# First attention: scores taken a second time with keys on the partitions, and the row maximum added as a third product

## What was changed

The first scores (queries on partitions) serve the maxima alone. VectorE splits the four heads' negated maxima into a high and a low part, spread over each head's strip; TensorE turns that small tile and ScalarE copies it back. A second set of scores is formed with keys on the partitions, from the high keys, the low keys, and a matrix with ones in two rows of each strip against the turned maxima. One ScalarE instruction per unit takes the exponential of 1,024 columns straight into the layout that the product with the values reads. PSUM pairs rotate among three, and the first scores are issued between the key and value projections. Outside the stage, r1's sums of absolute values go from VectorE to ScalarE behind a0, `weight_means` and the first ternary roundings go from f1 to b0, later ones to f3 and r1, four mask exponentials go from f3 to b0, and the two weight copies (`w1_high`, `w3_high`) move one place later each.

```diff
-        row_neg = sb("row_neg", [P, 2 * TILES, 2, TT])
+        row_neg = sb("row_neg", [P, TILES, QUADS, TT])
+        first_rows, picked = sb("first_rows", [P, 1]), sb("picked", [P, P], F32R)
...
+        neg_rows, neg_parts = ret_high, ret_low[:].rearrange("p o (t i h a) -> p o t i h a", t=TT, i=QUADS, h=2)
...
+        PAIRS = (SE[:, 0:2, :], XYP[:], SE[:, 2:4, :])
+        QK_BANKS = {"a0": ((XB, YB), (SE[:, 2, :], SE[:, 3, :])), "r1": ((SE[:, 0, :], SE[:, 2, :]), (SE[:, 1, :], SE[:, 3, :]))}
...
+            act.dma_start(first_rows[:], T["first_rows"]).then_inc(sem["low_in"], 16)
...
             heads_high("a0")
+            act.wait_ge(*sem.at("low_in", 32))
+            copy(picked[:], ones[:], "picked", scale=first_rows[:, 0:1])
             act.wait_ge(*sem.at("a0_v", 1))
             act.wait_ge(*sem.at("v_ones", 1))
             copy(v_ones[:, :, :, 0:DIM], O1[:].rearrange("p (t h d) -> p t h d", t=TT, h=HEADS), "a0_v_out")
-            def exp(n):
...
+            def neg_turned(o):
+                act.wait_ge(*sem.at("a0_negT", o + 1))
+                copy(neg_rows[:, o, :], O0[:, 0:S], "a0_neg_rows")
+            def exp(n, pair):
+                act.wait_ge(*sem.at("a0_scoresT", n + 1))
+                act.activation(probs[:, n // 2, 2 * (n % 2):2 * (n % 2) + 2].rearrange("p i k t -> p i (k t)"), PAIRS[pair], ACT.Exp).then_inc(sem["a0_exp"], 1)
...
-            units = 2 * TILES
-            exp(0)
-            for n in range(units):
-                if n + 1 < units:
-                    exp(n + 1)
-                probs_turned(n)
-                if n >= 2 and n % 2 == 0:
-                    out_of(n // 2 - 1)
+                copy(attT[:, c, :], (O0, XB)[c][:, 0:S], "a0_attT_out")
+            neg_turned(0)
+            exp(0, 1)
+            exp(1, 2)
+            neg_turned(1)
+            exp(2, 2)
+            exp(3, 0)
+            out_of(0)
+            neg_turned(2)
+            exp(4, 0)
+            exp(5, 1)
+            out_of(1)
+            neg_turned(3)
+            exp(6, 2)
+            exp(7, 0)
+            out_of(2)
+            out_of(3)
             att_turned(0)
-            out_of(TILES - 1)
             att_turned(1)
             x_turned("f1")
+            act.wait_ge(*sem.at("r1_in", 16 * 7))
+            for j, n in enumerate("qkvo"):
+                w = joined(r1_raw[n][:])
+                act.activation(big[:, 4096 + 1024 * j:4096 + 1024 * j + w.shape[-1]], w, ACT.Abs, scale=0.5 if n in "qk" else 1.0, accum_out=abs_sum[:, j:j + 1]).then_inc(sem["abs_sum"], 1)
             act.wait_ge(*sem.at("lam_sum", 1))
             act.activation(lam_exp[:], lam_sum[:], ACT.Exp).then_inc(sem["lam_exp"], 1)
-            act.wait_ge(*sem.at("w1_in", 16))
-            copy(joined(up_high["w1"][:]), joined(up_raw["w1"][:]), "w1_high")
             mask_exps(range(0, 4))
...
             act.wait_ge(*sem.at("b0_in", 16 * 8))
             for c in range(CT):
                 act.activation(wq[:, c, :], SE[:, 2, c * S:(c + 1) * S], ACT.Identity, bias=bq[:, c:c + 1]).then_inc(sem["b0_q_out"], 1)
-            act.wait_ge(*sem.at("w3_in", 16))
-            copy(joined(up_high["w3"][:]), joined(up_raw["w3"][:]), "w3_high")
+            act.wait_ge(*sem.at("w1_in", 16))
+            copy(joined(up_high["w1"][:]), joined(up_raw["w1"][:]), "w1_high")
             for c in range(CT):
...
             for c in range(CT):
...
+            act.wait_ge(*sem.at("w3_in", 16))
+            copy(joined(up_high["w3"][:]), joined(up_raw["w3"][:]), "w3_high")
...
             x_turned("a0")
-            dve.wait_ge(*sem.at("low_in", 16))
-            heads_low("a0")
-            def maximum(n):
+            dve.wait_ge(*sem.at("low_in", 32))
+            def maximum(n, pair):
                 dve.wait_ge(*sem.at("a0_scores", n + 1))
...
-            def probs_turned(n):
...
+                dve.wait_ge(*sem.at("a0_neg", 2 * o + 2))
+                wide = row_neg[:, o].rearrange("p i (t a) -> p t i a", a=1).to_broadcast([P, TT, QUADS, DIM])
+                dve.tensor_copy(neg_parts[:, o, :, :, 0], wide).then_inc(sem["a0_neg_high"], 1)
+                dve.wait_ge(*sem.at("a0_neg_high", o + 1))
+                dve.tensor_tensor(neg_parts[:, o, :, :, 1], wide, neg_parts[:, o, :, :, 0].bitcast(F32), ALU.subtract).then_inc(sem["a0_neg_parts"], 1)
...
-            units = 2 * TILES
-            maximum(0)
-            maximum(1)
-            for n in range(units):
-                if n + 2 < units:
-                    maximum(n + 2)
...
-                    dve.wait_ge(*sem.at("f0_scaled", CT))
-                    divided(0)
-                if n == 3:
-                    dve.wait_ge(*sem.at("f0_sums", 1))
-                    dve.scalar_tensor_tensor(out=W["f0"][:], in0=O0[:, 0:C].rearrange("p (a c) -> p a c", a=1).to_broadcast([P, CT, C]), scalar=-1.0 / C,
-                                             in1=W["f0"][:], op0=ALU.mult, op1=ALU.add).then_inc(sem["f0_centred"], 1)
-            abs_sums("qk")
+            queries_low("a0", 0)
+            keys_low("a0", 0)
+            maximum(0, 0)
+            queries_low("a0", 1)
+            maximum(1, 1)
+            neg_split(0)
+            keys_low("a0", 1)
+            maximum(2, 2)
+            maximum(3, 0)
+            neg_split(1)
+            maximum(4, 0)
+            maximum(5, 1)
+            neg_split(2)
+            maximum(6, 1)
+            maximum(7, 2)
+            neg_split(3)
+            dve.wait_ge(*sem.at("f0_scaled", CT))
+            divided(0)
+            dve.wait_ge(*sem.at("f0_sums", 1))
+            dve.scalar_tensor_tensor(out=W["f0"][:], in0=XB[:, 0:C].rearrange("p (a c) -> p a c", a=1).to_broadcast([P, CT, C]), scalar=-1.0 / C,
+                                     in1=W["f0"][:], op0=ALU.mult, op1=ALU.add).then_inc(sem["f0_centred"], 1)
             divided(1)
-            abs_sums("vo")
-            dve.wait_ge(*sem.at("abs_sum", 4))
-            dve.tensor_scalar(abs_sum[:, 0:2], abs_sum[:, 0:2], 0.5, None, ALU.mult).then_inc(sem["abs_halved"], 1)
             residual("a0", OB, False)
             dve.wait_ge(*sem.at("a0_res", TT))
             raw_start("f1")
-            weight_means()
-            scale_ternary("q")
-            round_ternary("q")
+            dve.wait_ge(*sem.at("r1_in", 16 * 7))
             dve.tensor_tensor(norm_root[:, 0, :], normw[:], normw[:], ALU.mult).then_inc(sem["norm_sq"], 1)
             dve.wait_ge(*sem.at("norm_sq", 1))
             dve.tensor_scalar(norm_root[:, 0, :], norm_root[:, 0, :], F32_EPS, None, ALU.add).then_inc(sem["norm_sq"], 1)
...
             x_turned("b0")
-            scale_ternary("k")
-            round_ternary("k")
+            weight_means()
+            scale_ternary("q")
+            round_ternary("q")
             scale_ternary("v")
-            round_ternary("v")
             dve.wait_ge(*sem.at("b0_k", 1))
             dve.wait_ge(*sem.at("b0_in", 16 * 8))
             for c in range(CT):
                 dve.tensor_scalar(wk[:, c, :], SE[:, 3, c * S:(c + 1) * S], bk[:, c:c + 1], 0.5, ALU.add, ALU.mult).then_inc(sem["b0_k_out"], 1)
-            scale_ternary("o")
...
                 dve.tensor_copy(wide_pT[:, 2 * c + 1, :, :], (YB, O1[:])[c].rearrange("p (k q) -> p k q", k=TT)).then_inc(sem["b0_pT_dve"], 1)
-            round_ternary("o")
+            round_ternary("k")
...
             dve.wait_ge(*sem.at("norm_root", 2))
             dve.tensor_scalar(ret_cols[:, 2, :], norm_root[:, 1, :], ret_scale[:, 4:5], None, ALU.mult).then_inc(sem["ret_cols"], 1)
+            round_ternary("v")
+            scale_ternary("o")
             raw_residual("f3")
...
             x_turned("r1")
             hadamard_low(2)
             hadamard_low(3)
-            heads_low("r1")
+            for b in range(2):
+                queries_low("r1", b)
+                keys_low("r1", b)
+            round_ternary("o")
...
-            x_ready("a0", 0)
-            x_ready("a0", 1)
             plain = [(c, xT) for c in range(CT)]
-            for b in range(2):
-                pe.wait_ge(*sem.at("a0_q_in", 16))
-                heads_of("a0", b, W["a0_q"], b, "q", plain)
-                pe.wait_ge(*sem.at("a0_k_in", 16))
-                heads_of("a0", b, W["a0_k"], 2 + b, "k", plain)
-            pe.wait_ge(*sem.at("a0_v_in", 16))
-            tokens_out(O1[:], xT, W["a0_v"], "a0_v")
-            def scores(n):
+            def scores(n, pair):
...
-                if n:
-                    pe.wait_ge(*sem.at("a0_pT_act", n))
...
+                pe.wait_ge(*sem.at("a0_neg_parts", o + 1))
+                for t in range(TT):
+                    ins = pe.transpose(O0[:, tok(t)], neg_parts[:, o, t].rearrange("p i h a -> p (i h a)").bitcast(F32), ident[:])
+                ins.then_inc(sem["a0_negT"], 1)
+            def scores_turned(n, pair):
+                o, half = n // 2, n % 2
+                for kt in range(TT):
+                    for m in range(3):
```

(188 more changed lines are left out.)

18 lines of the change are left out of this document (2 added, 16 removed).

## The program it belongs to

```python
q, k, v = (to_heads(layernorm(x) @ W.T) for W in (Wq, Wk, Wv))       # 16 heads of 16
scores = jnp.einsum('bhqd,bhkd->bhqk', q, k) * SCALE
probs = jax.nn.softmax(scores, axis=-1)
attn = jnp.einsum('bhqk,bhkd->bhqd', probs, v)
x = x + merge_heads(attn) @ Wo.T
...
# r1: w is replaced by its ternary form
scale = 1.0 / jnp.clip(jnp.mean(jnp.abs(w)), 1e-05, None)
q = jnp.clip(jnp.round(w * scale), -1.0, 1.0) / scale
```

## Where the time went without the edit

| | us |
|---|---|
| median of 3 runs | 213.6 (213.21 to 214.33) |
| the profiled execution | 214.19 |
| its span on the slowest core (core 7) | 212.1 |
| spans of the other cores | 202.3 to 210.0 |
| busy PE / VectorE / ScalarE / GpSimd | 185.7 / 119.3 / 81.9 / 50.1 |

### One profiled run, no edit

The page is one execution under the profiler, slowest core; times in us unless marked ns, Lnnn a source line. Parts: engine busy times, 40 slices in busy tenths (PEclk is TensorE's granted clock), DMA queues, the critical chain, the costliest instruction groups (busy, mean ns, idle before and its releaser), DMA issues.

```text
span 212.1 us, 3378 instructions; the slowest of 8 cores (202.3 to 212.1 us)
## 1 busy us (share of the span) xinstructions
PE 185.7 (88%) x1336; PEld 153.5 (72%) x1336; DVE 119.3 (56%) x271; ACT 81.9 (39%) x180; POOL 50.1 (24%) x46
## 2 busy tenths in 40 slices
PE   7699799968948989977997899979994999999994
PEld 6487667646726767866666799858884778879993
DVE  2225746677976986757856353552299364054433
ACT  1123958831074640874124243501248404004331
POOL 5102898000452002499422100040000000020000
PEclk9799859999988999999769999999997556999999
DMA  5979799910000000000000000004650001200001
GB/s 124 275 133 308 195 292 296 270 40 0 0 0 0 3 0 0 0 3 0 3 0 2 0 3 0 0 3 118 131 53 0 3 0 23 76 0 3 0 0 49
DMA packets 20494, 12.76 MB, mean 60 GB/s; under 512 B 11840, under 2 KB 18880, under 8 KB 20480
## 3 DMA queue, kind: packets, MB, share of 16 engines
q1 hardware_dynamic: 16544, 10.91, 20.2%
q10 hardware_dynamic: 3936, 1.65, 3.1%
HBM read 11.25 MB, written 1.31 MB: 59 GB/s over the span
## 4 chain that ended last, share of the span: by engine, by line
PE 62%; DVE 17%; ACT 7%; DMA 6%; issue 4%; POOL 1%; POOLq 0%; ACTq 0%; DVEq 0%
PE SE L1018 11%; PE SE L1051 6%; PE O L952 5%; PE O L1110 4%; PE XY L1090 4%; PE O L1027 4%; DMA ident<-in_ident 3%; PE O L976 3%; PE SE L952 3%; PE SE L987 2%; PE SE L1077 2%; PE SE L976 2%; ACT mask L413 2%; PE XY L963 2%; PE SE L1243 2%
## 5 line engine op out<-in xcount | busy, mean ns | idle before, releaser
L952 PE MATMUL SE<-ones 128*128 128x256 f32 x122 | 31.8, 402 | 1.1 <-POOL ones L343 1.1
L952 PEld LDWEIGHTS SE<-ones 128*128 128x128 f32 x122 | 23.5, 202 | 4.0 <-POOL ones L343 1.1
L319 POOL TENSOR_TENSOR rstd<-spread_of,half_pow 128x1 f32<-128x1 f32 x12 | 7.1, 592 | 78.5 <-DVE spread_of L598 78.5
L952 PE MATMUL O<-ones 128*128 128x256 f32 x74 | 19.0, 416 | 0.0
L952 PEld LDWEIGHTS O<-ones 128*128 128x128 f32 x74 | 15.3, 210 | 3.0 <-issue 0.6
L1027 PE MATMUL O<-w_high,hid_parts 128*128 128x256 f32 x64 | 14.0, 286 | 0.8 <-DVE hid_parts L703 0.8
L1018 PE MATMUL SE<-xT_high,w_high 128*128 128x256 f32 x64 | 13.1, 286 | 0.3
L701 DVE TENSOR_TENSOR heads_out<-SE,heads_out 128x256 f32<-128x256 f32 x16 | 6.8, 425 | 11.6 <-ACT heads_out L445 11.3
L717 DVE TENSOR_REDUCE row_neg<-SE 128x4 f32<-128x1024 f32 x8 | 9.7, 1222 | 6.1 <-PE SE L1077 6.1
L466 ACT ACTIVATE big<-SE,row_neg 128x256 f32<-128x256 f32 x32 | 12.5, 489 | 1.3 <-DVE row_neg L717 1.3
L1018 PE MATMUL SE<-xT_high,w_low 128*128 128x256 f32 x64 | 12.8, 282 | 0.0
(11 more groups left out here) (235 smaller groups left out, 413.3 us busy)
## 6 DMA issues: line engine op xcount, KB each, us to landing
w_low_raw<-in_w SPq DMA_DIRECT2D x2, 1024.0 KB, 12.1
w_a<-in_w SPq DMA_DIRECT2D x1, 1024.0 KB, 13.7
w_a_q<-in_a_q SPq DMA_DIRECT2D x1, 512.0 KB, 6.7
w_a_k<-in_a_k ACTq DMA_DIRECT2D x1, 512.0 KB, 9.0
ternary_q_raw<-in_r_q SPq DMA_DIRECT2D x1, 512.0 KB, 8.4
ternary_k_raw<-in_r_k SPq DMA_DIRECT2D x1, 512.0 KB, 9.1
ternary_o_raw<-in_r_o SPq DMA_DIRECT2D x1, 512.0 KB, 9.6
w_a_v<-in_a_v SPq DMA_DIRECT2D x1, 256.0 KB, 7.5
```

The source lines that it names most:

```text
L319: pool.tensor_tensor(rstd[:, t:t + 1], spread_of[:, t:t + 1], half_pow[:, t:t + 1], ALU.pow).then_inc(sem[f"{p}_rstd"], 1)
L952: pe.matmul(to[:, 0:2 * P], ones[:], ones[:].rearrange("p (a n) -> p a n", a=1).to_broadcast([P, 2, P]), start=True, stop=True)
```

## Forecast, written ahead of the run

The prediction took TensorE to bound the changed first attention, with few waits. From 213.6 us it took 4 (output projection), 1.8 (f1's first residual) and 0.5 (clock), less a little for caution: 208.0 us, range 204.0 to 212.0.

## On the chip

The edit cost 4.7% of the run time.

The change makes the kernel slower: 225.72 us median of 4 runs (221.96 to 228.22) against 213.97 us, ratio 1.047 (95% interval 1.038 to 1.057). Ratios in this document compare only the executions in which no die of the chip ran slowed at a lower clock; here these are 221.96 us and the profiled one, 225.12 us.

What follows compares the result with a forecast made beforehand.

Steps and rivals of the forecast that it cites:

- VectorE loses its copy and gets the two small splits.: First attention, between first scores and output projection: VectorE drops a copy and gains two small splits, given no time.
- The output projection: End of the first attention: forecast to start about 4 us earlier, from laying out the new order by durations.
- The other moved pieces: Ahead of the retention layer: fewer mask exponentials, but a ternary rounding right before its first mask; taken to cancel.
- What limits the stage is then TensorE itself, with few waits.: First attention, first scores to output projection, 30.0 us before: after the change TensorE sets the time, its work unchanged.
- the busiest link: Old first-attention loop: ScalarE, 1.56 us of exponentials and 0.60 us of copying per unit, 17.3 us in all.
- The strongest way to the other side: Longer chain per head group halves TensorE's clock, roundings ahead of the retention layer add time: about 215 us; slower: 0.06.
- f1's first residual: Next layer's start: a ternary rounding that delayed it moves later, giving about 1.8 us besides the output projection's 4.
- The exponential of 1,024 columns: ScalarE in the first attention: one instruction per unit, about 1.02 us against 2.16 for exponentials and copy together.
- The second scores: TensorE in the first attention: three products instead of two, about 1.0 us per unit, replacing 1.06 us transpose blocks.
- The next queries' and keys' projections: Behind f1's first residual: TensorE's shorter idle may save part of a stretch at low clock, put at 0.5 us.

## Looking back

### Why the prediction was wrong

The prediction was 208.0 us, faster (0.974 of the kernel before); the kernel takes about 225. **The cause is that VectorE, in two places where the change puts SBUF-only instructions on the critical path, waits for GpSimd's long instructions to end.** The first place is the split of the maxima in the first attention (a cast and a subtraction that divide them into a high and a low part), the second the rounding of the last ternary weight in front of the retention layer's first mask multiply. With GpSimd's work moved behind VectorE's in both places, and nothing else changed, the kernel takes 207.57 us, 0.977 of the kernel before on the same chip, where the whole change as it stands is at 1.047.

- *"VectorE loses its copy and gets the two small splits."* This step failed. The sum gives the splits no time and leaves out what runs beside them. By itself a split is 0.23 + 0.29 us. Beside GpSimd's six butterflies (instructions of 2.34 us each that transform a feed-forward weight, from 20 to 35 us on core 3) it took 2.24 + 2.44 us there and up to 2.36 + 2.44 elsewhere, and on every core two or three of the four splits were hit; the excess is 5.7 to 8.3 us a core. The output projection, forecast 4 us earlier, came 6.5 us later (median of the cores). With the butterflies alone held back until the last split, the ratio fell from 1.047 to 1.024.
- *"The other moved pieces (fewer mask exponentials ahead of the retention layer, but a ternary rounding right before its first mask) I let cancel."* This failed too. The last ternary rounding, 0.7 + 0.7 us at its old place, took 2.48 + 4.87 us beside GpSimd's two subtractions of some 4.7 us (the low parts of two feed-forward weights), and TensorE idled 6.8 us. With the subtractions alone held back the kernel took 214.28 us (1.012). With the rounding alone moved in the kernel before, it took 220.12 us (1.040). Without the collision the moved pieces do about cancel: from the first residual of the next layer (f1) to the retention layer's first mask it is 40.4 us, against 41.5 before (medians).
- *"What limits the stage is then TensorE itself, with few waits."* So it is only without the collisions. (In the old loop, where ScalarE was taken for the busiest link, TensorE was busy 25.2 to 25.9 of the 30 us from 20 to 50 us, and ScalarE 18.0 to 18.5.) As the change stands, TensorE first waits 4.8 us, then runs at half clock (0.50 to 0.53 from 25 to 45 us on core 3). The strongest way to the other side named this fall of the clock and a time of 215 us; it was right in kind, and it named the roundings ahead of the retention layer too, but it put the clock down to the length of the chain and the roundings' price down to their own time. With both collisions removed the same chain and the same matmuls ran with a mean clock of 1.00 from 20 to 50 us on four cores, and 0.77 to 0.89 on the others, against 0.60 to 0.77 with them and 0.89 to 1.00 before the change: most of the lost clock was a consequence of the waits. Not all of it is explained. With the butterflies alone held back, one core had a clock of 0.50 from 25 to 35 us while TensorE was busy throughout and no split waited, and seven of the eight cores had some stretch at half clock; with both edits it was four, before the change five. The Trainium skill (TensorE: Matmul & The Clock Gate) describes a clock that gates down behind idle time; the trace agrees, with 1.25 us of work between 20 and 25 us on core 3, and 0.53 behind it.
- *Sizes of the terms.* Without the collisions the sum comes out nearly as forecast: the output projection 3.4 us earlier (4 forecast), f1's first residual 5.6 us (5.8), the first mask 6.7 us (6.3), in medians over the cores. The exponential of 1,024 columns was put at 1.02 us and took 1.02. The second scores were put at 1.0 us a unit and took 49.67 - 48.68 = 0.99. The first residual of f1 was to gain 1.8 us and gained 9.07 - 6.64 = 2.4, since GpSimd's bias addition also fell from 1.73 to 1.27 us with no VectorE scaling beside it. The next queries' and keys' projections, 4.89 us in the chain at a granted clock of 0.73, took 3.71 us at full clock: 1.2 us where 0.5 was put.

The trace of before had a warning. On the same 1,024 columns the same VectorE instruction (line 678) had two lengths, the long one beside GpSimd's bias addition (timeline of the kernel before, core 7):

```profile
54.35 0.75 DVE L672 TENSOR_SCALAR ternary_q_raw<-ternary_q_raw,ret_scale 128x1024 f32<-128x1024 f32 x1
...
54.50 1.73 POOL L333 TENSOR_TENSOR x<-x,f_bias 128x512 f32<-128x512 f32 x1
...
55.14 1.64 DVE L678 TENSOR_SCALAR ternary_q_raw<-ternary_q_raw 128x1024 f32<-128x1024 f32 x1
...
63.73 0.69 DVE L678 TENSOR_SCALAR ternary_k_raw<-ternary_k_raw 128x1024 f32<-128x1024 f32 x1
```

The Trainium skill (SBUF — State Buffer, Who interferes with whom) has the rule: VectorE and GpSimd share a pair of SBUF ports; beside a copy, cast or scalar operation in a two-port mode whoever issues first has the pair for the whole instruction and the other "fully blocks", and a VectorE instruction with two SBUF inputs contends with a GpSimd instruction that reads SBUF. The runs agree: the cast (SBUF to SBUF) and the subtraction (two SBUF inputs) end 0.1 us after GpSimd's instruction, the rounding (SBUF to SBUF) 0.55 us after it; the maxima and the mask multiplies, with an operand in PSUM, keep 1.23 and about 0.5 us each. In which mode the cast and the rounding ran, no trace shows.

What stays open: with the collisions gone, two of eight cores (four, with the butterflies alone moved) still show TensorE standing 1 to 3.6 us ahead of the second product with the values. No semaphore and no data explains it in the profile; the DMA share is 0.85 or more in each of these stalls. Whether the bulk weight loads cause it was not tried. Open too is why, with the butterflies alone moved, the clock stays at half on one core from 23 to 36 us with no wait over 1.2 us ahead of it.

### What to carry to other kernels

Before an SBUF-to-SBUF VectorE instruction goes on the critical path, look at what GpSimd does in that stretch: its price is not its own length but what is left of GpSimd's instruction, here 0.5 us turned into 4.7 and 1.4 into 7.4. Where the same line of VectorE has two durations for one shape in a trace, find out what ran beside the long one before moving it. A wait that starts the helper engine after the critical instruction is cheap when the helper's result is needed much later; here two such waits turned a loss of 4.7% into a gain of 2.3%, each against the kernel before as it ran beside them.

### What the runs showed of the hardware

- VectorE waits for GpSimd and GpSimd goes on nearly at its pace: the butterflies take 2.34 to 2.39 us each whether or not a split waits beside them, the two subtractions for the feed-forward weights 9.5 us together beside the rounding and 9.1 without it. The price is uneven over cores: the butterflies start when their weight has landed, between 20.4 and 25.6 us, and the excess of the splits was 5.7 us on core 4, 6.6 on core 7 and 8.3 on core 3.
- The other way round GpSimd pays: its bias addition of 512 columns took 1.73 us when it started at 54.50 us, during VectorE's scaling (0.75 us from 54.35), and 1.27 us where no such instruction of VectorE ran.
- A wait can cost TensorE twice: on core 3, 4.84 us of waiting, and 3.47 us more from 31.6 us on, went with a granted clock of 0.50 to 0.53 from 25 to 45 us.
